# Counts of two row blocks taken from a second load in the tail, and side blocks spread over three row blocks

### What does this kernel compute?

```
h   = relu(layernorm(x))                 # x: 8192 x 128
x1  = silu((adj @ h ) @ W + b)           # adj: 8192 x 8192, float32, zeros and ones
x2  = silu((adj @ x1) @ W + b)
out = x + x2
```

### Which lines change?

It moves the counting of the side blocks and of the "pack" and "lone" blocks of row blocks 2 and 3 out of the main part. These blocks are loaded a second time in the tail, into four slots in the space of h; with the four of row block 0 that makes 44 late blocks, dealt out over the tail by one for every 7 tiles. ScalarE counts each, ahead of the tail's Silu, and VectorE sums the 13 side blocks there ("check"). Side blocks are taken without a sum in the main part: eight in row block 1, three in row block 2 and two in row block 3. The comparison of the counts moves from ahead of the tail to its thirteenth row block.

```diff
+SIDES_IN = {1: SIDE_ROWS[:8], 2: SIDE_ROWS[8:11], 3: SIDE_ROWS[11:]}
-END_COUNTS = [(0, c, "count") for c in (0, 1, 14, 15)]
+LATE_ROWS = (2, 3)
+LATE_KINDS = ("side",)
+LATE_SLOTS = 4
+LATE_TILES = 7
-TAIL_FLAG = 6
+TAIL_FLAG = 14
...
+def counted_late(v):
+    return v.kind in LATE_KINDS or v.kind in ("pack", "lone") and v.row in (0,) + LATE_ROWS
...
-COUNTED = [v.row > 0 and v.kind != "first" or v.kind in ("again", "count") for v in VISITS]
+COUNTED = [not counted_late(v) and (v.row > 0 and v.kind != "first" or v.kind in ("again", "count")) for v in VISITS]
...
+LATE_BY = [min(len(LATE_OF), tiles // LATE_TILES) for tiles in TAIL_TILES]
...
+        late_ring = h_parts[:, :, :, :].rearrange("p a t u -> p (a t u)").bitcast(f32)
...
+            sp.wait_ge(visit_used, USED[LAST_OF[RB - 1]])
+            asked = 0
             for t, (rb, _) in enumerate(TAIL_ITEMS):
+                while asked < min(LATE_BY[t] + LATE_SLOTS, len(LATE_OF)):
+                    load_block(MAIN + asked)
+                    asked += 1
                 sp.wait_ge(residual_added, t + 1)
                 sp.dma_start(tiles(out_v, rb), tiles(x_all, rb)).then_inc(out_stored, 16)
...
+            copy_x1_sums(RB - 1)
+            swish(RB - 1)
             for t in range(RB):
+                for k in range(LATE_BY[t - 1] if t else 0, LATE_BY[t]):
+                    count(MAIN + k)
                 sc.wait_ge(z_biased, RB + t + 1)
                 nc.scalar.activation(act_t[t % 2], act_t[t % 2], ACT.Silu).then_inc(act_done, 1)
...
-                if i in COUNT_COLUMN:
+                if i in COUNT_COLUMN and i not in CHECKED:
...
+            def check_side(i):
+                if CHECKS[i] > 1:
+                    ve.wait_ge(side_checked, CHECKS[i] - 1)
+                else:
+                    ve.wait_ge(pack_steps, len(PACK_STEPS))
+                ve.wait_ge(chunk_loaded[LOAD_SLOT[i]], LOADED[i])
+                k = COUNT_COLUMN[i]
+                nc.vector.scalar_tensor_tensor(out=folded[:, :].bitcast(f8), in0=loaded(i), scalar=1.0,
+                                               in1=code.broadcast_to([P, CHUNK]),
+                                               op0=ALU.is_equal, op1=ALU.mult, saturate=False,
+                                               accum_out=ones_direct[:, k:k + 1]).then_inc(side_checked, 1)
...
                 if i < len(TAIL_ITEMS[t][1]) - 1:
+                    if i == 0 and t:
+                        check_sides(t - 1)
                     if t > 1 and i == 0:
                         tail_bias(t - 1)
                         residual(t - 1)
                     continue
                 tail_sum(t)
+                if t and len(TAIL_ITEMS[t][1]) == 1:
+                    check_sides(t - 1)
+                if t == TAIL_FLAG - 2:
+                    compare_counts()
...
+            def side_banks(n):
+                phase = VISITS[SIDES[n]].phase
+                if phase == 1:
+                    return bank_first[0] if n % 2 else bank_again, bank_unit[n % 2]
+                return bank_again, bank_both[(phase + 1) % 2]
```

More of the change, by code:

```diff
@@ L80 @@
 TAIL_ROWS = (2, 3, 4, 5, 6, 7, 1, 8, 14, 9, 0, 10, 11, 12, 15, 13)
-TAIL_FLAG = 6
+TAIL_FLAG = 14
 def x1_places(phase):
-    if phase in (1, RB):
+    if phase == 1:
         return {"neigh": -1, "z": -1, "bias": 0, "swish": 0, "low": 1}
@@ L103, in phase_visits @@
         return [(0, c, kind_of(0, c)) for c in range(CH)]
-    if row == RB:
-        return END_COUNTS
     runs = [[c for c in (2 * g, 2 * g + 1) if c >= row] for g in range(row // 2, GR)]
@@ L109, in phase_visits @@
         order = [(1, c, kind_of(1, c)) for run in runs for c in run]
-        sides = [(n, 0, "side") for n in SIDE_ROWS]
+        sides = [(n, 0, "side") for n in SIDES_IN[1]]
         mixed = order[:SIDES_FROM]
@@ L114, in phase_visits @@
         return mixed + [(1, 0, "both")]
-    more = AGAIN_AT.get(row, [])
+    more = AGAIN_AT.get(row, []) + [(n, 0, "side") for n in SIDES_IN.get(row, ())]
     placed = [((k + 0.5) / len(runs), 0, k, [(row, c, kind_of(row, c)) for c in run]) for k, run in enumerate(runs)]
@@ L119, in phase_visits @@
     return [v for _, _, _, vs in sorted(placed) for v in vs]
-VISITS = [Visit(n, at, *v) for n in range(RB + 1) for at, v in enumerate(phase_visits(n))]
+VISITS = [Visit(n, at, *v) for n in range(RB) for at, v in enumerate(phase_visits(n))]
+MAIN = len(VISITS)
+def counted_late(v):
+    return v.kind in LATE_KINDS or v.kind in ("pack", "lone") and v.row in (0,) + LATE_ROWS
+LATE_OF = [i for i, v in enumerate(VISITS) if counted_late(v)]
+CHECKED = [i for i in LATE_OF if VISITS[i].kind == "side"]
+OTHERS = [i for i in LATE_OF if VISITS[i].kind != "side"]
+LATE_OF = [i for _, i in sorted([((k + 0.5) / len(CHECKED), i) for k, i in enumerate(CHECKED)] +
+                                [((k + 0.5) / len(OTHERS), i) for k, i in enumerate(OTHERS)])]
+VISITS += [Visit(RB, at, VISITS[i].row, VISITS[i].c, "count") for at, i in enumerate(LATE_OF)]
 INDEX = {(v.row, v.c, v.kind): i for i, v in enumerate(VISITS)}
@@ L132, in running, with running_sum @@
     return out
+def running_sum(counts):
+    total, out = 0, []
+    for n in counts:
+        total += n
+        out.append(total)
+    return out
 BY_SCALAR = [v.row == 0 and v.kind == "first" and v.c in MADE_BY_SCALAR for v in VISITS]
-COUNTED = [v.row > 0 and v.kind != "first" or v.kind in ("again", "count") for v in VISITS]
+COUNTED = [not counted_late(v) and (v.row > 0 and v.kind != "first" or v.kind in ("again", "count")) for v in VISITS]
 VECTOR_TOOK = running(v.kind != "count" and not a for v, a in zip(VISITS, BY_SCALAR))
@@ L145 @@
 AGAIN_OF = [i for i, v in enumerate(VISITS) if v.kind == "again"]
-LOAD_SLOT = [i % (SLOTS + MORE_SLOTS) if i < CH else i % SLOTS for i in range(len(VISITS))]
+MAIN_SLOTS = SLOTS + MORE_SLOTS
+LOAD_SLOT = [i % MAIN_SLOTS if i < CH else i % SLOTS for i in range(MAIN)]
+LOAD_SLOT += [MAIN_SLOTS + i % LATE_SLOTS for i in range(len(LATE_OF))]
 SLOT_BEFORE = [max((j for j in range(i) if LOAD_SLOT[j] == LOAD_SLOT[i]), default=None) for i in range(len(VISITS))]
@@ L165 @@
                                            if v.kind in ("lone", "both", "side", "again"))}
+DIRECT = len(COUNT_COLUMN)
+CHECKS = running(i >= MAIN and LATE_OF[i - MAIN] in CHECKED for i in range(len(VISITS)))
+COUNT_COLUMN.update({MAIN + k: COUNT_COLUMN[i] for k, i in enumerate(LATE_OF) if i in COUNT_COLUMN})
 TAKES = [i for i, v in enumerate(VISITS) if v.kind != "count" and not BY_SCALAR[i]]
@@ L174 @@
 LONE_3_AT = {TAKE_AFTER[i]: n for i, n in LONE_2_AT.items()}
-PACK_STEPS = [(i, k) for i in range(len(VISITS))
+PACK_STEPS = [(i, k) for i in range(MAIN)
               for k, at in enumerate((PACK_3_AT, LONE_3_AT, PACK_2_AT, LONE_2_AT, PACK_1_AT)) if i in at]
@@ L192 @@
 TAIL_UNITS = [(t, i) for t, (_, units) in enumerate(TAIL_ITEMS) for i in range(len(units))]
+TAIL_TILES = running_sum(sum(TPC if is_lone(row, g) else GT for u in units for g in u) for row, units in TAIL_ITEMS)
+LATE_BY = [min(len(LATE_OF), tiles // LATE_TILES) for tiles in TAIL_TILES]
 def graph_block(nc, x, adj, w, b, out):
@@ L236, in graph_block @@
         ln_a, ln_b, ln_c, ln_r, ln_n = (ln_space[:, (6 + i) * KT:(7 + i) * KT] for i in range(5))
-        filled_direct = sb("filled_direct", [P, len(COUNT_COLUMN)], f32)
-        ones_direct = sb("ones_direct", [P, len(COUNT_COLUMN)], f32)
+        filled_direct = sb("filled_direct", [P, DIRECT], f32)
+        ones_direct = sb("ones_direct", [P, DIRECT], f32)
         filled = sb("filled", [P, len(FULL_GROUP), 4], f32)
@@ L265, in graph_block @@
         w_loaded = sem("w_loaded")
-        chunk_loaded = [sem(f"chunk_loaded{i}") for i in range(SLOTS + MORE_SLOTS)]
+        chunk_loaded = [sem(f"chunk_loaded{i}") for i in range(MAIN_SLOTS + LATE_SLOTS)]
         vector_took = sem("vector_took")
@@ L269, in graph_block @@
         counts_made = sem("counts_made")
+        side_checked = sem("side_checked")
         pack_steps = sem("pack_steps")
@@ L321, in graph_block @@
         more_ring = x1_parts[:, :, :, :].rearrange("p a t u -> p (a t u)").bitcast(f32)
+        late_ring = h_parts[:, :, :, :].rearrange("p a t u -> p (a t u)").bitcast(f32)
         def loaded(i):
             s = LOAD_SLOT[i]
+            if s >= MAIN_SLOTS:
+                return late_ring[:, (s - MAIN_SLOTS) * CHUNK:(s - MAIN_SLOTS + 1) * CHUNK]
             return ring[:, s, :] if s < SLOTS else more_ring[:, (s - SLOTS) * CHUNK:(s - SLOTS + 1) * CHUNK]
@@ L353, in _, with load_block @@
             load_x(1)
-            for i, v in enumerate(VISITS):
+            def load_block(i):
+                v, before = VISITS[i], SLOT_BEFORE[i]
+                if before is not None:
+                    if not BY_SCALAR[before] and VISITS[before].kind != "count":
+                        sp.wait_ge(vector_took, VECTOR_TOOK[before])
+                    if BY_SCALAR[before] or COUNTED[before]:
```

(75 more changed lines are left out.)

### What does the profiler show before the change?

How to read it: one execution, slowest core, us unless ns; L and a number is a source line. 1 busy time by engine, 2 the same in 40 slices (tenths; PEclk the granted TensorE clock), 3 DMA queues, 4 the chain that set the end, 5 groups by cost and what they waited for, 6 DMA issues and landing times.

```text
span 976.1 us, 12433 instructions
## 1 busy us (share of the span) xinstructions
PE 925.2 (95%) x4354; PEld 432.3 (44%) x4354; DVE 732.9 (75%) x1248; ACT 623.2 (64%) x905; POOL 0.2 (0%) x4
## 2 busy tenths in 40 slices
PE   2779999999999999999999999999999989999996
PEld 0334443443444444444444444444444435444453
DVE  7878888999999988887979797987777333343453
ACT  6889999999798796959586877675847130000001
POOL 0000000000000000000000000000000000000000
PEclk9899999999999999999999999999999999999999
DMA  9999999999999998989898999898989240000001
GB/s 382 397 412 422 420 405 400 422 421 421 412 403 399 407 376 322 414 293 390 317 378 338 408 360 400 332 382 325 370 297 364 103 172 22 22 12 12 33 33 45
DMA packets 42545, 298.78 MB, mean 306 GB/s; under 512 B 4720, under 2 KB 4976, under 8 KB 7024
## 3 DMA queue, kind: packets, MB, share of 16 engines
q1 hardware_dynamic: 42480, 297.95, 76.9%
HBM read 293.73 MB, written 4.19 MB: 305 GB/s over the span
## 4 chain that ended last, share of the span: by engine, by line
PE 81%; DMA 8%; ACT 5%; DVE 4%; issue 2%; DVEq 0%; ACTq 0%; SPq 0%
PE bank_first L946 33%; PE bank_unit L983 20%; PE bank_both L953 18%; DMA adj_ring<-adj_dram 8%; ACT signs L480 3%; PE bank_unit L973 2%; PE bank_again L953 2%; PE bank_z L918 2%; PE bank_again L973 1%; PE bank_first L973 1%; DVE f_ring L650 1%; DVE f_ring L645 1%; DVE unpacked L605 1%; PE bank_first L918 1%; ACT acc L414 1%
## 5 line engine op out<-in xcount | busy, mean ns | idle before, releaser
L946 PE MATMUL bank_first<-f_ring,h_parts 128*128 128x512 fp8e4 x1944 | 502.4, 383 | 36.7 <-DVE h_parts L633 21.5
L645 DVE SCALAR_TENSOR_TENSOR f_ring<-adj_ring,columns 128x2048 fp8e4<-128x2048 f32 x140 | 318.4, 2288 | 35.3 <-PE bank_both L953 26.9
L946 PEld LDWEIGHTS bank_first<-f_ring,h_parts 128*128 128x128 f16 x1944 | 190.3, 99 | 271.3 <-DVE h_parts L633 27.1
L472 ACT ACTIVATE signs<-adj_ring 128x2048 uint8<-128x2048 uint32 x140 | 267.5, 1911 | 41.3 <-DMA adj_ring<-adj_dram 39.9
L480 ACT ACTIVATE signs<-adj_ring 128x1024 uint8<-128x1024 uint32 x232 | 259.9, 1128 | 12.6 <-DMA adj_ring<-adj_dram 10.2
L953 PE MATMUL bank_both<-f_ring,x_parts 128*128 128x512 fp8e4 x856 | 255.5, 380 | 0.0
L983 PE MATMUL bank_unit<-unpacked,x_parts 128*128 128x512 fp8e4 x992 | 221.7, 381 | 3.8 <-DVE x_parts L739 2.9
L650 DVE TENSOR_SCALAR f_ring<-adj_ring 128x2048 fp8e4<-128x2048 f32 x119 | 144.8, 1222 | 25.0 <-PE bank_both L953 14.4
L983 PEld LDWEIGHTS bank_unit<-unpacked,x_parts 128*128 128x128 f16 x992 | 97.3, 98 | 119.0 <-issue 3.7
L700 DVE TENSOR_SCALAR unpacked<-packed 128x128 uint32<-128x128 uint32 (+1 forms) x340 | 61.9, 255 | 92.0 <-PE bank_unit L983 92.0
L953 PEld LDWEIGHTS bank_both<-f_ring,x_parts 128*128 128x128 f16 x856 | 83.9, 98 | 101.7 <-issue 1.1
(11 more groups left out here) (67 smaller groups left out, 313.3 us busy)
## 6 DMA issues: line engine op xcount, KB each, us to landing
adj_ring<-adj_dram SPq DMA_DIRECT2D x266, 1024.0 KB, 7.9
x_parts<-adj_dram SPq DMA_DIRECT2D x6, 1024.0 KB, 24.5
acc<-x_dram SPq DMA_DIRECT2D x4, 1024.0 KB, 9.9
adj_ring<-x_dram SPq DMA_DIRECT2D x1, 4096.0 KB, 12.9
out_dram<-adj_ring SPq DMA_DIRECT2D x16, 256.0 KB, 2.0
w_sb<-w_dram SPq DMA_DIRECT2D x1, 64.0 KB, 20.3
b_sb<-b_dram SPq DMA_DIRECT2D x1, 64.0 KB, 22.7
```

The source lines that it names most:

```text
L472: nc.scalar.activation(signs[:, SCALAR_TOOK[i] % 2, :], words, ACT.Sign, accum_out=filled_direct[:, k:k + 1]).then_inc(scalar_took, 1)
L645: nc.vector.scalar_tensor_tensor(out=to, in0=word, scalar=1.0, in1=code.broadcast_to([P, CHUNK]), op0=ALU.is_equal, op1=ALU.mult, saturate ...
L946: last = nc.tensor.matmul(bank_first[v.row % 2][:, :], part[:, v.c * TPC + t, :], adj_tile, start=i == FIRST_OF[v.row] and t == 0 and part ...
```

### How fast was the old version?

| | before |
|---|---|
| median of three runs | 978.56 us |
| profiled execution, its time | 978.23 us |
| its span | 976.1 us |
| TensorE matmul busy | 925.2 us (95%) |
| VectorE busy | 732.9 us (75%) |
| ScalarE busy | 623.2 us (64%) |
| moved by the DMA engines | 298.78 MB, mean 306 GB/s |

### What happened to the run time?

Change in run time: +0.17%.

| | before | after |
|---|---|---|
| median, 19 runs each | 979.09 us | 980.87 us |
| profiled execution, its span | 976.1 us | 977.6 us |
| TensorE / VectorE / ScalarE busy | 925 / 733 / 623 us | 924 / 748 / 628 us |
| moved by the DMA engines | 299 MB | 341 MB |

The ratio is 1.0017, with a 95% interval of 1.001 to 1.0024: a little slower, where about 3 us faster had been forecast.

The account below looks back on a forecast made before the run. TensorE was taken to bound the kernel, busy 925 of 976 us, so only its gaps could be won. The terms -2.5 - 0.9 + 0.5 gave about -3 us: 975.5 us, range 968 to 983 us.

Parts of the forecast that it names:

- The main part, forecast -2.5 us: 135 to 165 us, and 62 to 80 us: fewer ScalarE counts, loads at 422 GB/s, about 2.5 us won.
- the stretch from 62 to 80 us: Early main part: at 422 GB/s, it and 135 to 165 us together would be about 2.8 us shorter.
- The tail's start, forecast -0.9 us: Tail's start: the 0.9 us unpacking wait goes with the late comparison; the 2.9 us x1 wait and half-speed matmuls stay.
- The stall, forecast +0.5 us: Tail: late loads, counts and checks fill ScalarE to nearly nine tenths over ten row blocks; 0.5 us of stalls allowed.
- strongest way to the other side: Tail: Silu queues behind load-waiting counts; TensorE stalls 1.5 us in each of six row blocks, 984 us; slower given 0.23.

### Why was the prediction wrong?

The forecast was 975.5 us, a gain of about 3 us from three terms; the kernel took 980.87 us against 979.09 (ratio 1.0017).

The cause of the outcome: the change does win time, and gives it back at two places that have nothing to do with where it won. One is a stall in the tail, 4.9 us in the profiled pair (one traced execution of each kernel) with the half-speed matmuls behind it; a fifth slot for the late blocks, those that the tail loads a second time for their counts, alone brought the kernel from 1.0017 to 0.9972 of the time before. The other is the end, 2.1 us; moving SyncE's closing branch over the unused general path alone, by instructions that do nothing, brought it from 1.0017 to 0.9996. With both taken away the kernel took 975.29 us (ratio 0.9952). What is won is 3.8 us by this median, 4.7 us by the ratio; the 5.6 us of the profiled pair is the largest lead among the profiled runs, and luck of TensorE's clock is part of it (second point below).

- **The main part, forecast -2.5 us: right in cause, and in size as far as the traces tell.** The forecast said that ScalarE's counting gives blocks back late around 135 to 165 us, and that the side blocks' new places change nothing. Before, ScalarE's counts were the last to give a slot back in all 15 waits of SyncE's loads from 130 to 168 us, 31.8 us in all; with the change it was VectorE in 14 of 15. From 145 to 155 us the rate rose from 377 to 423 GB/s, and the tail started at 769.5 instead of 772.3 us. With all side blocks put back into row block 1 and the counts left in the tail, it started at 769.4 us, and the kernel took the same time (1.0018). In all five profiled runs with the late counts it started at 768.9 to 769.7 us, in the two with the old ones at 770.9 and 772.3 us: 2.2 us between the averages. Whether the stretch from 62 to 80 us gave its part stays open: the rate there was 394 to 420 GB/s with the late counts, and 408 and 415 without.
- **The tail's start, forecast -0.9 us: the place was right, the size near it in most runs.** The forecast left the half-speed matmuls behind the wait for the last x1 block in place and took the 0.9 us wait for the unpacking as the price. That wait came after 32 matmuls that ran partly at half speed and so hid some of it: in a run of the kernel before in which they ran at full speed the wait was 2.65 us, and TensorE's third group of matmuls began 20.6 us after the first in both. Without the wait full speed is worth something, and the profiled run of the changed kernel, whose clock happened to stay at 1.00, got 2.8 us. In the four other profiled runs without the wait TensorE did fall to half speed for a time; the gain was 1.1 to 1.3 us in three of them and none in the fourth.
- **The stall, forecast +0.5 us: this step failed.** The sum found ScalarE busy to nearly nine tenths, took that as room enough, and allowed half a microsecond. It measured 4.9 us in the profiled pair, and 5.1 and 3.1 us in the two other profiled runs with four slots. The busy share wasn't the limit: it was 66 to 74% from 800 to 920 us. The late blocks that are counted ahead of one Silu make a batch. With four slots, the fifth block of a batch waits for the first one's slot; where the first is a side block, VectorE lets go of it only in the next row block of the tail, after TensorE's first matmuls there, and the Silu that VectorE needs next stands behind the count of that fifth block. ScalarE sat idle for 8.46 us in the middle of this. The forecast's strongest way to the other side was near: Silu behind counts that wait for loads, at 1.5 us in each of six row blocks. It didn't have the slot that VectorE holds, and so not the place: in the order in which the kernel deals out the 44 blocks, one batch alone, the sixth, has a side block first and a fifth block behind it, and there TensorE's wait of 2.45 us came. A smaller wait, of 0.47 us one row block earlier, was gone with the fifth slot too; its chain wasn't followed.
- **The end: no term stood in the sum.** From SyncE's branch over the general path to the next instruction 2.4 us passed after and 0.5 us before. With 30 idle instructions added to SyncE's queue, the kernel before itself took 2.6 us there and 980.74 us in all (1.0018). The change had added 30 instructions to that queue (563 before, 593 after). The Trainium skill ("Runtime: NRT & Kernel Launch", section "Instruction fetch mechanics") says that a taken branch whose target lies outside the pages already fetched waits for a DMA fetch. The runs agree: where the branch took long, and only there, 8 KB of instructions were moved between it and the next instruction, and that took about 2 us more.

What the argument lacked was a walk through one batch of late blocks, slot by slot, in the order in which SyncE, ScalarE and VectorE reach them, and a term for the last 5 us, behind the last residual.

### What carries over to other kernels?

Work moved into idle engines was paid for here by its order and its buffers, not by its busy time: follow one slot through load, every reader and the next load, and look for a reader that itself waits on what stands behind that load. Where a wait follows half-speed matmuls, read it as a lower bound of what it would be at full speed (0.93 and 2.65 us here). And when a program branches over a long unused part at its end, a change of some tens of instructions ahead of it on the same queue can add or take away a cost there, 2 us in this case, so compare the last microseconds of two traces before putting a difference of 0.2% down to the change itself.

### What did the runs show of the hardware that was not expected?

- Straight-line instructions added to SyncE's queue, 30 of them, made the kernel before 1.7 us slower, and 98 made the changed kernel 1.7 us faster, by the medians; from the branch over the same general path to the next instruction it took 0.5 us or 2.4 to 2.6 us.
- After the same 2.90 us wait at the tail's start TensorE's granted clock fell to 0.83 in the 10 us window behind it in the runs with the fifth slot and with both edits, to 0.84 in the one with the branch moved, and to 0.69 in the one with all side blocks in row block 1; in the profiled run of the changed kernel it stayed at 1.00. The kernel before showed both, too: 8.77 and 7.08 us for the 32 matmuls behind that wait. No run shows what decides it.
- Idle time of TensorE between 155 and 235 us was 1.7 us with the side blocks spread and 5.8 us with them in row block 1, with the main part ending at 769.5 and 769.4 us: behind loads at 421 GB/s this idle time had no price.
